# Two fused attention layers on eight cores: the first layer's matmuls as 64x64 quarters of the array

**Profile.** The page is one execution under the profiler, slowest core; times in us unless marked ns, Lnnn a source line. Parts: engine busy times, 40 slices in busy tenths (PEclk is TensorE's granted clock), DMA queues, the critical chain, the costliest instruction groups (busy, mean ns, idle before and its releaser), DMA issues.

```text
span 601.3 us, 6655 instructions; the slowest of 8 cores (597.6 to 601.3 us)
## 1 busy us (share of the span) xinstructions
PE 575.2 (96%) x2510; PEld 337.0 (56%) x2510; DVE 385.5 (64%) x526; ACT 384.0 (64%) x555; POOL 138.6 (23%) x66
## 2 busy tenths in 40 slices
PE   3999999999999999999989999999999999998996
PEld 2665433333333333333358878777888788886885
DVE  2777866666666666650088869977666868855434
ACT  3754846666666666678577555457788868884562
POOL 0853000000000000000068428765566500000000
PEclk9998999999999999999999999999999999998999
DMA  8300000000000000000000000000100012103000
GB/s 208 128 1 2 0 1 0 1 1 2 0 1 0 2 0 1 0 3 1 0 2 1 0 1 1 1 0 2 19 0 2 0 9 45 44 9 52 2 0 36
DMA packets 4338, 8.67 MB, mean 14 GB/s; under 512 B 1234, under 2 KB 1490, under 8 KB 4306
## 3 DMA queue, kind: packets, MB, share of 16 engines
q1 hardware_dynamic: 4306, 8.24, 5.8%
HBM read 6.10 MB, written 2.11 MB: 14 GB/s over the span
## 4 chain that ended last, share of the span: by engine, by line
PE 89%; DVE 7%; DMA 1%; issue 1%; ACT 1%; DVEq 0%; SPq 0%
PE ps L749 28%; PE ps L553 20%; PE ps L570 19%; PE ps L736 5%; PE ps L501 4%; PE ps L648 4%; PE ps L701 2%; PE ps L588 2%; DMA att<-w_parts 1%; DVE first_neg L1238 1%; PE ps L657 1%; DVE xs L1232 1%; PE ps L683 1%; DVE plo L1327 1%; DVE ring_halves L1151 1%
## 5 line engine op out<-in xcount | busy, mean ns | idle before, releaser
L553 PE MATMUL ps<-k0s,q0s 64*128 64x512 f32 x512 | 128.6, 621 | 0.1
L1327 DVE TENSOR_TENSOR plo<-prob,phi 128x1024 fp32r<-128x1024 f32 x64 | 89.9, 1405 | 34.0 <-ACT prob L1019 34.0
L1010 ACT ACTIVATE phi<-ps 128x1024 fp32r<-128x1024 f32 x64 | 65.7, 1027 | 63.5 <-PE ps L736 63.0
L553 PEld LDWEIGHTS ps<-k0s,q0s 64*128 64x128 f32 x512 | 44.6, 188 | 77.4 <-issue 31.3
L1113 POOL TENSOR_TENSOR att<-att,prob 128x1024 f32<-128x1024 f32 x30 | 74.0, 2467 | 39.7 <-DVE plo L1327 39.4
L1244 DVE TENSOR_REDUCE unit_neg<-ps 128x1 f32<-128x1024 f32 x48 | 58.7, 1224 | 37.7 <-PE ps L648 37.4
L1091 POOL TENSOR_TENSOR plo<-xs,phi 128x1024 fp32r<-128x1024 f32 x7 | 17.8, 2540 | 252.7 <-ACT phi L939 252.7
L749 PE MATMUL ps<-phi,v_low 128*128 128x512 f32 x256 | 70.2, 400 | 4.1 <-DVE att L1389 1.9
L749 PE MATMUL ps<-phi,v_high 128*128 128x512 f32 x256 | 69.7, 395 | 0.0
L1151 DVE TENSOR_SCALAR_CACHE_REDUCE ring_values<-ps 128x1024 f32<-128x1024 f32 x40 | 48.0, 1223 | 27.4 <-PE ps L553 27.3
L1019 ACT ACTIVATE prob<-ps 128x1024 f32<-128x1024 f32 x64 | 65.3, 1021 | 0.0
(11 more groups left out here) (137 smaller groups left out, 788.3 us busy)
## 6 DMA issues: line engine op xcount, KB each, us to landing
xs<-x_in SPq DMA_DIRECT2D x8, 512.0 KB, 11.0
y_out<-xs SPq DMA_DIRECT2D x8, 256.0 KB, 2.3
att<-z_dram SPq DMA_DIRECT2D x4, 256.0 KB, 4.8
att<-w_parts SPq DMA_DIRECT2D x1, 384.0 KB, 13.0
att<-w_parts SPq DMA_DIRECT2D x1, 256.0 KB, 8.2
wo0s<-w_o SPq DMA_DIRECT2D x1, 128.0 KB, 12.8
ident<-identity SPq DMA_DIRECT2D x1, 64.0 KB, 8.7
z_dram<-rzg SPq DMA_DIRECT2D x4, 2.0 KB, 4.1
```

The lines of the kernel that those rows point to most:

```text
L553: last = mm(dst[:, j, :], q0[half, t * P:(t + 1) * P], k0[half, cols(n)], start=True, stop=True)
L1010: nc.scalar.activation(phi[:, u % SLOTS, :].rearrange("p (k n) -> p k n", k=2), banks, ACT.Exp).then_inc(s1_hi, 1)
L1327: nc.vector.tensor_tensor(plo[:, u % SLOTS, :], prob[:, u % SLOTS, :], phi[:, u % SLOTS, :].bitcast(F32), ALU.subtract).then_inc(s1_lo, 1)
```

**Starting point.**

| | us |
|---|---|
| median of 3 runs | 602.75 |
| lowest, highest | 602.03, 628.17 |
| the profiled execution's own time | 603.08 |
| its span, slowest core | 601.3 |
| spans of the eight cores | 597.6 to 601.3 |
| TensorE matmul busy | 575.2 (96%) |
| VectorE busy | 385.5 (64%) |
| ScalarE busy | 384.0 (64%) |

**Computes.**

```python
def _L0_conv_ref(x, Wq, bq, Wk, bk, Wv, bv, Wo, bo, gamma):   # 256 channels, 64 for q, k, v
    q = _conv1x1(x, Wq, bq).reshape(b, -1, hw)
    k = _conv1x1(x, Wk, bk).reshape(b, -1, hw)
    v = _conv1x1(x, Wv, bv).reshape(b, -1, hw)
    energy = jnp.einsum('bcn,bcm->bnm', q, k)
    att = jax.nn.softmax(energy.reshape(b, hw * hw), axis=-1).reshape(b, hw, hw)
    out = jnp.einsum('bcm,bmn->bcn', v, att).reshape(b, -1, h, w)
    out = _conv1x1(out, Wo, bo)
    return gamma[0] * out + x

def _L1_conv_ref(x, Wq, bq, Wk, bk, Wv, bv, gamma):           # 32 for q, k; 256 for v
    energy = jnp.einsum('bdi,bdj->bij', q, k)
    attention = jax.nn.softmax(energy, axis=-1)
    out = jnp.einsum('bcj,bij->bci', v, attention)
    return gamma[0] * out.reshape(b, c, h, w) + x
```

**Change tried.** The energies of a block become four matmuls of 64 rows and 64 columns, one on each quarter of the array, and so does the attention: each 128-row contraction is cut into rows 0 to 63 and 64 to 127, whose partial sums go to two banks. ScalarE copies the first partial sum to SBUF and VectorE adds the second. Since the sums of two chunks now take four banks, the energies have two buffers in place of three. The loop takes one block of energies, then one of attention. The output projections get other places in the loop and other banks, and that of chunk 2 comes behind it.

```diff
--- before.py
+++ after.py
@@ -58,8 +58,9 @@
           + [(IN_HALF, s) for s in range(6, HALVES_PLACES)] + [(IN_WEIGHTS, 0)])
 RING = len(PLACES)
 E_AHEAD = RING - 3
-EBUF = 3
-EBANK = 2
+EBUF = 2
+FOLD_BANK = 3
+SUM_BANK = 6
 
 
 def last_block(place):
@@ -75,10 +76,10 @@
 SHARES_AT = BLOCKS - 12
 TURN_MAX_BEHIND = 2
 FOLD_AT = 2 * P
-WO_AT = {BLOCKS - 18: 0, BLOCKS - 14: 3, BLOCKS - 12: 4, BLOCKS - 8: 5, BLOCKS - 6: 6, BLOCKS - 4: 1, BLOCKS - 2: 2}
-WO_ORDER = list(WO_AT.values()) + [NC - 1]
-WO_BANK = {0: 2, 3: 4, 4: 6, 5: 4, 6: 6, 1: 4, 2: 6, NC - 1: 2}
-WO_MOVE_AT = {BLOCKS - 10: 3, BLOCKS - 8: 4, BLOCKS - 6: 5, BLOCKS - 4: 6}
+WO_AT = {BLOCKS - 20: 3, BLOCKS - 18: 4, BLOCKS - 13: 5, BLOCKS - 8: 0, BLOCKS - 6: 6, BLOCKS - 4: 1}
+WO_ORDER = list(WO_AT.values()) + [2, NC - 1]
+WO_BANK = {3: 4, 4: 6, 5: 4, 0: 0, 6: 6, 1: 4, 2: 6, NC - 1: 2}
+WO_MOVE_AT = {BLOCKS - 16: 3, BLOCKS - 14: 4, BLOCKS - 8: 5, BLOCKS - 3: 6}
 WO_SLOT = {3: 0, 4: 1, 5: 2, 6: 3}
 
 
@@ -310,13 +311,13 @@
 
         ps = ctx.enter_context(nc.psum_tensor("ps", [P, 8, BANK], F32))
 
-        def energy_bufs(i):
-
-            return EBUF if i >= U0 else EBUF - 1
-
         def energy_banks(i):
-            first = EBANK + 2 * (i % energy_bufs(i))
+            first = (4 if i >= U0 else 2) + 2 * (i % EBUF)
             return ps[:, first:first + 2, :]
+
+        def sum_bank(n, r):
+
+            return 2 * (n % 2) + r
 
         x_loaded = [sem(f"x_loaded{n}") for n in range(NC)]
         w0_loaded = sem("w0_loaded")
@@ -351,6 +352,7 @@
         neg_set = sem("neg_set")
         s0_exp = sem("s0_exp")
         s0_av = sem("s0_av")
+        s0_half = sem("s0_half")
         s0_out = sem("s0_out")
         all_max = sem("all_max")
         shares_set = sem("shares_set")
@@ -543,14 +545,16 @@
 
                     pe.wait_ge(p0_q, i // 2 + 1)
                     pe.wait_ge(p0_k, i // 2 + 1)
-                if i >= EBUF - 1:
-
-                    pe.wait_ge(s0_evac, max(i - energy_bufs(i) + 1, U0 if i >= U0 else 0))
+                if i >= EBUF:
+
+                    pe.wait_ge(s0_evac, max(i - EBUF + 1, U0 if i >= U0 else 0))
                 dst = energy_banks(i)
                 for j in range(2):
                     t = 2 * u + j
                     half = slice(j * D0, (j + 1) * D0)
-                    last = mm(dst[:, j, :], q0[half, t * P:(t + 1) * P], k0[half, cols(n)], start=True, stop=True)
+                    for h in range(0, P, D0):
+                        last = mm(dst[h:h + D0, j, :], q0[half, t * P + h:t * P + h + D0], k0[half, cols(n)],
+                                  start=True, stop=True)
                 last.then_inc(s0_energy, 1)
 
             def turn_max(n):
@@ -559,7 +563,7 @@
                 if n >= 2:
 
                     pe.wait_ge(s0_out, n - 1)
-                mm(ps[:, n % 2, 0:P], lane_max[:, n:n + 1].to_broadcast([P, P]), ident[:],
+                mm(ps[:, sum_bank(n, 0), 0:P], lane_max[:, n:n + 1].to_broadcast([P, P]), ident[:],
                    start=True, stop=True).then_inc(lanes_turned, 1)
 
             def attend0(i):
@@ -567,23 +571,28 @@
 
                 pe.wait_ge(s0_exp, i + 1)
                 for j in range(2):
-                    last = mm(ps[j * D0:(j + 1) * D0, n % 2, :], v0[:, 2 * u + j, :],
-                              ring(i)[:, j * BANK:(j + 1) * BANK], start=u == 0, stop=u == U0 - 1)
+                    for r in range(2):
+                        rows = slice(r * D0, (r + 1) * D0)
+                        last = mm(ps[j * D0:(j + 1) * D0, sum_bank(n, r), :], v0[rows, 2 * u + j, :],
+                                  ring(i)[rows, j * BANK:(j + 1) * BANK], start=u == 0, stop=u == U0 - 1)
                 last.then_inc(s0_av, 1)
 
             def project_out(n):
 
                 pe.wait_ge(s0_out, n + 1)
                 pe.wait_ge(wo_loaded, 16)
-                if n == NC - 1:
-
-                    pe.wait_ge(*x1_done(0))
-                elif n in (5, 6, 1, 2):
-
-                    pe.wait_ge(wo_moved, WO_ORDER.index(n) - WO_ORDER.index(5) + 1)
-                else:
+                if n in (3, 4):
 
                     pe.wait_ge(s0_evac, BLOCKS)
+                elif n == 0:
+
+                    pe.wait_ge(s0_out, NC - 1)
+                elif n == 2:
+
+                    pe.wait_ge(rsum_set, 1)
+                elif n in (5, 6, 1):
+
+                    pe.wait_ge(wo_moved, (5, 6, 1).index(n) + 1)
                 for k in range(CT):
                     last = mm(ps[:, WO_BANK[n] + k, :], wo0s[:, k * P:(k + 1) * P], att[:, cols(n)],
                               start=True, stop=True)
@@ -618,27 +627,28 @@
             for column, first, step in ((0, WQK1, 4 * D1), (1, WV1, C), (2, WV1 + P, C)):
                 for k in range(CT):
                     start = first + k * step
-                    last = mm(ps[:, 1, FOLD_AT + column:FOLD_AT + column + 1], w1raw[:, start:start + P],
+                    last = mm(ps[:, FOLD_BANK, FOLD_AT + column:FOLD_AT + column + 1], w1raw[:, start:start + P],
                               gbo[:, k:k + 1], start=k == 0, stop=k == CT - 1)
             last.then_inc(folded, 1)
-            for i in range(0, BLOCKS, 2):
-                for ahead in (i + E_AHEAD, i + 1 + E_AHEAD):
-                    if ahead < BLOCKS:
-                        energy0(ahead)
+            for i in range(BLOCKS):
+                if i + E_AHEAD < BLOCKS:
+                    energy0(i + E_AHEAD)
                 turned = i + E_AHEAD - TURN_MAX_BEHIND
-                if turned < BLOCKS and turned % U0 == U0 - 2:
+                if turned < BLOCKS and turned % U0 == U0 - 1:
 
                     turn_max(turned // U0)
+                if i == U0:
+
+                    pe.wait_ge(fold_set, 2)
                 if i in WO_AT:
                     project_out(WO_AT[i])
                 if i == BLOCKS - 2:
 
                     pe.wait_ge(lanes_sum, 1)
-                    pe.wait_ge(s0_out, NC - 1)
-                    mm(ps[:, 0, 0:1], ones[:, 0:1].to_broadcast([P, P]), lane_sum[:, 0:1],
+                    pe.wait_ge(wo_moved, len(WO_SLOT))
+                    mm(ps[:, SUM_BANK, 0:1], ones[:, 0:1].to_broadcast([P, P]), lane_sum[:, 0:1],
                        start=True, stop=True).then_inc(sum_full, 1)
                 attend0(i)
-                attend0(i + 1)
 
             def pair(g, bank):
 
@@ -657,6 +667,7 @@
                 mm(ps[:, i % 2, :], qs[0:K1, i * P:(i + 1) * P], ks[0:K1, cols(j)],
                    start=True, stop=True).then_inc(unit_energy, 1)
 
+            project_out(2)
             project_out(NC - 1)
             parts1 = ((w1_hi, xhi), (w1_lo, xhi), (w1_hi, xlo))
 
@@ -902,7 +913,7 @@
             def move_out0(n):
 
                 act.wait_ge(s0_av, (n + 1) * U0)
-                nc.scalar.copy(att[:, cols(n)], ps[:, n % 2, :]).then_inc(s0_out, 1)
+                nc.scalar.copy(att[:, cols(n)], ps[:, sum_bank(n, 0), :]).then_inc(s0_half, 1)
 
             def move_wo(n):
 
@@ -1158,7 +1169,7 @@
 
             def negate_max(n):
                 dve.wait_ge(lanes_turned, n + 1)
-                nc.vector.tensor_reduce(neg_max[:, n:n + 1], ps[:, n % 2, 0:P], AX.X, ALU.max,
+                nc.vector.tensor_reduce(neg_max[:, n:n + 1], ps[:, sum_bank(n, 0), 0:P], AX.X, ALU.max,
                                         negate=True).then_inc(neg_set, 1)
 
             def sum_exponentials():
@@ -1193,29 +1204,40 @@
                 evacuate0(i)
             def fold_biases():
                 dve.wait_ge(folded, 1)
-                nc.vector.tensor_tensor(bqk1[:], ps[:, 1, FOLD_AT:FOLD_AT + 1], pc[:, BQK1:BQK1 + 1],
+                nc.vector.tensor_tensor(bqk1[:], ps[:, FOLD_BANK, FOLD_AT:FOLD_AT + 1], pc[:, BQK1:BQK1 + 1],
                                         ALU.add).then_inc(fold_set, 1)
-                nc.vector.tensor_tensor(bv1[:], ps[:, 1, FOLD_AT + 1:FOLD_AT + 1 + CT], pc[:, BV1:BV1 + CT],
+                nc.vector.tensor_tensor(bv1[:], ps[:, FOLD_BANK, FOLD_AT + 1:FOLD_AT + 1 + CT], pc[:, BV1:BV1 + CT],
                                         ALU.add).then_inc(fold_a, 1)
                 dve.wait_ge(fold_a, 1)
                 nc.vector.tensor_scalar(bv1g[:], bv1[:], pc[:, G1:G1 + 1], None, ALU.mult).then_inc(fold_b, 1)
                 dve.wait_ge(fold_b, 1)
                 nc.vector.tensor_tensor(gbv[:], bv1g[:], gbo[:], ALU.add).then_inc(fold_set, 1)
 
+            def add_half0(n):
+                dve.wait_ge(s0_half, n + 1)
+                nc.vector.tensor_tensor(att[:, cols(n)], ps[:, sum_bank(n, 1), :], att[:, cols(n)],
+                                        ALU.add).then_inc(s0_out, 1)
+
             for i in range(E_AHEAD, BLOCKS):
                 evacuate0(i)
-                if i % U0 == 0 or i == BLOCKS - 1:
+                if i % U0 == 1 and i > U0 + 1 or i == BLOCKS - 1:
 
                     negate_max(NC - 1 if i == BLOCKS - 1 else i // U0 - 1)
```

(9 more changed lines are left out.)

**After the run.** The kernel now needs 2.8% less time.

| | before | after |
|---|---|---|
| median, us | 602.75 (3 runs), 601.85 (7 runs beside the experiments) | 585.35 (4 runs, 585.19 to 585.67) |
| ratio | 1 | 0.9718, 95% interval 0.9694 to 0.9741 |
| the profiled execution's own time | 603.08 | 585.37 |
| span, slowest core | 601.3 | 583.6 |
| granted clock of the cores | 0.992 to 0.997 | 0.992 to 0.998 |

The ratio compares 585.19 to 585.67 us with 602.03 and 602.75 us: executions in which one die was granted a lower clock (628.17 and 630.91 us of the kernel before, 653.98 us in one of the experiments) are left out of all comparisons.

A forecast was written before the change was run, and what follows sets the result against it. The prediction took TensorE to bound the kernel where the change acts. From 602.75 us it took 16 us saved at changes of tile shape and added 2 us of cost: 588.75, rounded to 589 us, range 583 to 602.

The forecast's parts named there:

- TensorE bounds the loop, the arithmetic does not shrink, and the gap is at the change of shape: Loop: TensorE is always busy, a block's arithmetic stays, and the time between energies and attention of different tile shapes can go.
- The price of a change, 0.15 us: Loop: 1.72 us of a block's 1.87 is work, the other 0.15 us comes at the change of tile shape.
- The saving in the loop: Over the 104 steps that energies and attention share, one shape throughout saves 104 x 0.15 = 16 us.
- Twice the instructions: TensorE in the loop: quarters need twice the instructions, 32 to issue in 1.72 us; listed against the gain.
- The rival: Loop: quarters don't all start together, a block takes 2.05 us, 19 us lost, 623 us; slower by over 2% 0.12.
- Two microseconds of cost behind and around the loop: End of the layer: eighth addition beside ScalarE's copy of 0.59 us, chunk 2's output projection behind the loop; 2 us.
- two energy buffers suffice: Energy buffers: two instead of three are enough, as an evacuation of 1.31 us has the whole next block to finish.
- The sum: Whole kernel: 602.75 - 16 + 2 = 588.75, rounded to 589 us.
- VectorE's additions: VectorE: seven additions of 128x512 fit its slack of some 0.5 us a block.

**Why the prediction was right, and where a term was off.**

The main cause of the 17 us: TensorE lost time at each change between two shapes of tiles (64 rows x 128 columns for the energies, 128 rows x 64 columns for the attention), and with all products on 64x64 quarters the loop has no such change but the few for the full-array product that turns each chunk's maxima. Neither kernel has a wait of TensorE for another engine inside the loop. Energies and attention of a block went from 1.895 us to 1.72 us, and 104 such steps from 199.4 to 182.1 us. With only the attention put back on column halves, and order, waits, buffers and additions left as in the changed kernel, a block took 2.03 us and the kernel 616.2 us, slower than before the change. With only the energies put back on row halves it was 2.08 us and 622.4 us. So block by block, either half of the change alone makes the kernel slower than none. One half alone with two blocks at a time was not run; by the prices below, an estimate, a block would take 1.72 + (0.15 + 0.16) / 2 = 1.875 us with the attention on column halves, near the 1.895 us of before.

**TensorE bounds the loop, the arithmetic does not shrink, and the gap is at the change of shape.** This held. All on quarters but in the old order, two blocks at a time, the kernel took 585.5 us, the same as block by block (585.4 us). On halves, the order decides: block by block instead of two and two took 622.3 us against 601.9 us; 18 of these 20 us are the second change in each block. In the loop, order matters only through the number of changes. The Trainium skill, page "TensorEngine Tiling (Array Packing)", section "Key Properties", says that "changing tiling mode (not just tile) drains the TensorE". The traces agree: where the shape changes, a stretch of 0.86 us becomes one of 1.01 to 1.06 us, and 0.10 us of this passes at its end, before the next stretch's first weight load starts.

**The price of a change, 0.15 us.** This term was too small for one of the two directions. The prediction took 1.87 us a block from a count of 214 matmul records in 50 us, and got 0.15 us a step. The count holds four records of the maxima's product and those that the window's ends cut, and the timeline beside it had 1.87 and 1.92 us, not 1.87 twice. From starts it is 1.92 + 1.87 us for two blocks, 1.895 a block, so 0.175 us a step over 1.72. Measured over four kernels, stretches with 64 columns of weights take 1.01 to 1.02 us, that is 0.15 to 0.16 over 0.86, and those with 128 columns 1.06 us, 0.20 over it. The saving in the loop was 17.4 us where 16 were forecast. It would have been 104 x 0.176 = 18.3 us, with a block at 1.894 and 1.718 us once the maxima are set apart; but the matmul that turns the lane maxima is a full-array product: it used to fall between two stretches that changed shape anyway (0.41 us more), and now makes its own two changes (0.97 - 0.86 ahead of it, 0.41, 0.91 - 0.86 behind it: 0.57 us), six times in the loop, 1 us in all.

**Twice the instructions.** The rival was that 32 instructions in 1.72 us would not issue in time and a block would take 2.05 us, for 623 us (602.75 + 19 is 622, and with the 2 us of cost it would be 624). It did not happen: four loads of 64 columns take 0.15 us together out of each 0.43 us, the rows say "0.28 <-issue" for the rest, and the loads arrive every 0.43 us.

**Two microseconds of cost behind and around the loop.** This term was mis-sized: measured from traces it is about nil, some 0.2 us. That two energy buffers suffice was right for the loop and not for the filling of the ring ahead of it, where TensorE now waited 1.3 us more for VectorE (0.59, 0.49 and 0.21 us). The loop started 0.3 us later on the slowest core and 0.7 us later on the mean of the eight; on the slowest core of the kernel before, part of the stretch from 40 to 60 us ran at the lower clock level, 1.2 GHz and not 2.4 (mean granted clock 0.91, against 1.00 after), so the mean of the cores is the better measure. The part between the loop and the second layer's attention became 0.5 us shorter. The last copy (0.59 us) and the new addition (0.69 us) run beside the first of two projections (that of chunk 2, which was moved there, and that of the last chunk); before, TensorE sat idle for 0.69 us at this place, waiting for the copy. The rows after, with the start of the two projections, the copy and the addition:

```profile
284.62 3.70 PE L597 MATMUL ps<-att,wo0s 128*128 128x512 f32 x8
284.76 0.59 ACT L916 COPY att<-ps 128x512 f32<-128x512 f32 x1 [5.68 <-PE ps L576]
...
285.45 0.69 DVE L1218 TENSOR_TENSOR att<-ps,att 128x512 f32<-128x512 f32 x1 [2.10 <-ACT att L916]
```

and the same place before:

```profile
303.95 1.98 PE L588 MATMUL ps<-att,wo0s 128*128 128x512 f32 x4 [0.69 <-ACT att L905]
```

**The sum.** 589 us were forecast and 585.35 measured. Of the 3.65 us between them, 0.25 us is the rounding of 588.75 to 589, and the rest are the 1.4 us more from the loop and the 2 us of cost that did not come. So the number came out lower than forecast by two terms that erred the same way. VectorE's additions went into slack as forecast: of 1.72 us a block VectorE needs 1.31, one addition takes 0.69 us every 16 blocks, and TensorE has no wait for it in the loop.

**What to carry to other kernels.**

Where TensorE alternates between products of different tile shapes, read the distance of starts of the stretches, not the busy share: 96% busy hid 17 us here. Bring both products to one common shape, even at twice the instructions and one more addition. If only one can be converted, converting it gains little or loses, and the length of the stretches counts: two blocks at a time instead of one was worth 20 us here, on halves; longer stretches than two were not run. A lone full-array product between quarters costs 0.57 us here, so a few of them next to each other should cost less (an estimate, not run). Where a copy or an addition must finish before such a product, put another one ahead of it, as the projection of chunk 2 stands here.

**What the runs showed of the hardware that was not expected.**

The price of a change of shape has two parts, and they lie on either side of it. Inside a stretch one pass follows the other every 0.43 us. The first loads of an attention stretch of the kernel before, then the last pass of a stretch and the first of the next, seen through windows so narrow that a row holds one pass:

```profile
150.66 0.20 PEld L570 LDWEIGHTS ps<-ring_halves,v0s 128*64 128x64 f32 x4 [0.76 <-issue]
151.15 0.14 PEld L570 LDWEIGHTS ps<-ring_halves,v0s 128*64 128x64 f32 x2 [0.29 <-ACT prob L899]
...
152.00 0.60 PE L570 MATMUL ps<-ring_halves,v0s 128*64 128x512 f32 x2
152.53 0.70 PE L553 MATMUL ps<-k0s,q0s 64*128 64x512 f32 x2
...
153.92 0.60 PE L553 MATMUL ps<-k0s,q0s 64*128 64x512 f32 x2
154.45 0.65 PE L570 MATMUL ps<-ring_halves,v0s 128*64 128x512 f32 x2
```

The first part lies ahead of the first load: from the last pass to the next stretch it is 0.53 us and not 0.43, 0.10 us more, for energies (153.92 to 154.45) as for attention (152.00 to 152.53). This holds in all four kernels with mixed shapes, to 0.01 us. The second part lies behind the start of the first load: the second pass follows after 0.49 us in a stretch with loads of 64 columns (150.66 to 151.15; 132 to 136 ns each) and after 0.54 us in one with loads of 128 columns (152.53 to 153.07; 185 to 188 ns each). That is 0.05 to 0.06 us more in the one and 0.10 to 0.11 in the other, and this part follows the load's length. Together they make 0.15 and 0.20 us. The changed kernel shows both around its full-array product for the maxima:

```profile
224.08 1.04 PE L556 MATMUL ps<-k0s,q0s 64*64 64x512 f32 x8
225.05 0.49 PE L566 MATMUL ps<-ident,lane_max 128*128 128x128 f32 x2
225.46 1.09 PE L576 MATMUL ps<-v0s 64*64 64x512 f32 x8
226.37 1.04 PE L556 MATMUL ps<-k0s,q0s 64*64 64x512 f32 x8
```

The quarters ahead of it take 0.97 us and those behind it 0.91, 0.11 and 0.05 us over 0.86.

With one shape the first loads start 0.42 us ahead of their matmuls, under the pass that runs; across a change they start only with the stretch, after 0.8 us without a load. The Trainium skill, page "TensorE: Matmul & The Clock Gate", section "Part 3: Packing small matmuls — row/col tiling", tells that a weight load which targets a non-conflicting row group or the background buffer is pulled ahead of running matmuls; the loads of the changed kernel do run ahead. That the second part is the first load standing in the open fits the rows of all kernels, but no run changed the load alone, so it is a reading and not shown. What TensorE does in the 0.10 us before that load no run shows.

The profile's word on the gap was misleading: before, it put 0.81 us of idle load path down to VectorE, and with the attention alone put back on column halves the same 0.81 us reads "issue". A releaser beside an idle load path, when the matmuls run on, names who came last and not what held the loads back.
